# Dense retrieval of a token-mixing stack: half of each pile's transfers moved from SyncE's queue to ScalarE's

## The chip, the cores and the metric

The kernel is one program on one core of a Trainium2 chip. A core has TensorE (matmuls, written PE in the profile, its weight loads PEld), VectorE (DVE), ScalarE (ACT), GpSimd (POOL) and SyncE (SP), each with its own instruction stream, and 16 DMA engines that they share. The metric is the time of one execution on the device in microseconds (us); lower is better.

## The reference

Four sequences of 576 tokens with 64 features pass through eight residual layers. The change touches the second one, a product-key memory. What matters of it:

```python
q = (x @ Wq_pk).reshape(b, n, P, HEADS, DIM_KEY).transpose(2, 0, 1, 3, 4)   # 2 halves, 8 heads
sim = jnp.einsum('pbnhd,pkhd->pbnhk', q, pk_keys)                           # 64 keys per half
scores, idx = jax.lax.top_k(sim, 16)
...
final_scores, pk_idx = jax.lax.top_k(score, 16)          # best 16 of 16 x 16 sums
final_scores = jax.nn.softmax(final_scores, axis=-1)
...
k = jnp.einsum('bnhk,bnhkd->bnhd', kv_scores, keys_table[ind])      # rows of a table of 4096 per head
v = jnp.einsum('bnhk,bnhkd->bnhd', kv_scores, values_table[ind])
```

After that comes causal attention with these `k` and `v`. For each token and head, 16 of 4096 table rows are summed with softmax weights.

## The kernel before

`dense_rows_stage` makes these sums for the 2304 tokens, 18 tiles of 128. Three of the eight heads ("drawn") fetch their rows with indirect DMAs from GpSimd (L978). ScalarE scales each fetched block (L1143) and TensorE sums them (L1034). Five heads are "dense": no row is fetched. The weight of every one of the 4096 table rows is computed and multiplied with the whole table.

The dense work is cut into 25 jobs, numbered 0 to 24: five groups of tiles (2, 4, 4, 4 and 4 tiles, so 256 tokens wide in group 0 and 512 in the others) times five heads. A job has 32 turns, c = 0 to 31; n counts turns over all jobs. In a turn TensorE makes two matmuls from `stack` into PSUM (`spread_chunk`, L1048 and L1049), ScalarE takes the exponential of the second into `E` (L1209), VectorE turns it into `W` by a comparison with the first (L1389), and TensorE multiplies `W` with 128 rows of the table (`weigh_chunk`, L1059, two turns behind). `spread_chunk(n)` waits for `w_made` of turn n - 2, so no engine runs more than two turns ahead.

`stack` is a buffer of two halves, one for each of two jobs in turn. Before job k can begin, its half must be filled from `parts` (the logits, split into three bf16 terms) and `marks` (ranks). `pile(k)` on SyncE does this with 32 DMAs of 64 KB (32 KB in group 0) in two sets of 16: s = 0 for the upper 64 partitions, s = 1 for the lower. Each reads 16 partitions and writes four slots of them. TensorE waits in `spread_chunk` at c = 0 for all 32.

In what order things happen is written out by hand as turn numbers. `turn_at(k)` is 4, but 19 when the next job belongs to the next group, since its marks are ready late. In job k the logits of job k + 1 are transposed at `turn_at(k)`, split on ScalarE at + 1 (`split_hi`, L1155) and + 4 (`split_mid`, L1159) and on VectorE at + 2 and + 5 (`split_lo`, L1371, which counts `lo_made`). SyncE's `pile(k + 1)` stands at + 6. So an ordinary pile is issued from c = 10, and the piles for jobs 5, 10, 15 and 20 from c = 25 of the job before. The pile of job 0 is issued before the turns begin; there ScalarE, after `split_mid(0)`, scales one draw, copies it out, and copies the projections and similarities of tile 3. All that ends with a table load for the exponential of turn 0.

VectorE also has to choose the top rows for the tiles of the next group (`choose`), in pieces spread over the turns. The last group has none of these pieces. ScalarE's other work (scales, copies) stands behind the exponential of its turn.

Of the kernel before, what the change touches and what calls it, by code (L numbers as in the profile page):

```python
# [131 lines left out]
def rows_of(ap, n):  # L132

    return ap.unsqueeze(1).to_broadcast([ap.shape[0], n, *ap.shape[1:]])
# [647 lines left out]
KEYS = 64  # L782
# [6 lines left out]
CHUNKS = KEYS // 2  # L789
# [8 lines left out]
def dense_rows_stage(nc, core, I, norm, kept, later):  # L798
# [7 lines left out]
    with Stage(nc, "pk") as at:  # L806
# [7 lines left out]
        stack = at.sb("stack", [P, 2, CHUNKS // 2, BANK], BF16)  # L814
# [17 lines left out]
        marks = at.sb("marks", [P, 2, DENSE_HEADS, BANK], BF16)  # L832
# [55 lines left out]
        def turn_at(k):  # L888

            return TURN_AT if k + 1 < len(jobs) and jobs[k + 1][0] == jobs[k][0] else LAST_TURN_AT  # L890
# [13 lines left out]
        with nc.Block() as block:  # L904
            @block.sync
            def _(sp):
                def load(k):
                    if k >= 2:
                        sp.wait_ge(acc_done, CHUNKS * (k - 1))
                    sp.dma_start(kv[:, k % 2, :, :].rearrange("p c n -> p (c n)"), I["kv"][jobs[k][1]]  # L910
                                 ).then_inc(kv_landed[k % 2], 16)

                def pile(k):
                    g, h = jobs[k]
                    N, b = width(k), k % 2
                    sp.wait_ge(lo_made, k + 1)
                    sp.wait_ge(marks_copied, 2 * first_tile[g + 1])
                    if k >= 2:
                        sp.wait_ge(x_made, CHUNKS * (k - 1))
                    for s in range(2):  # L920
                        for u in range(4):
                            lo = s * KEYS + 16 * u
                            for j in range(4):
                                of = parts[lo:lo + 16, b, j, 0:N] if j < 3 else marks[lo:lo + 16, g % 2, h, 0:N]
                                at_row = s * KEYS + 16 * j
                                slots = range(16)[4 * u:4 * u + 4] if s == 0 else range(16)[u::4]
                                sp.dma_start(stack[at_row:at_row + 16, b, slots.start:slots.stop:slots.step, 0:N],
                                             rows_of(of, 4)).then_inc(piled[b], 16)

                def store(k):  # L930
                    g, h = jobs[k]
                    sp.wait_ge(acc_copied, k + 1)
                    sp.dma_start(kept[h, :, first_tile[g] * P:first_tile[g + 1] * P], made[:, k % 2, 0:width(k)]
                                 ).then_inc(stored[k % 2], 16)

                def store_drawn(m):
                    t, j = draws[m]
                    sp.wait_ge(drawn_copied, m + 1)
                    sp.dma_start(kept[DENSE_HEADS + j, :, t * P:(t + 1) * P], drawn_out[:, m % 2, :]).then_inc(drawn_stored[m % 2], 16)

                load(0)
                sp.wait_ge(spread_made, 1)
                load(1)
                for m in range(first_drawn - 1):
                    store_drawn(m)
                pile(0)
                store_drawn(first_drawn - 1)
                for n in range(total):
                    k, c = n // CHUNKS, n % CHUNKS
                    if k and c == 3:  # L950
                        store(k - 1)
                        if k + 1 < len(jobs):
                            load(k + 1)
                    if k + 1 < len(jobs) and c == turn_at(k) + 6:
                        pile(k + 1)
                    if n - DRAWN_AFTER in draw_at:
                        store_drawn(draw_at[n - DRAWN_AFTER])
                store(len(jobs) - 1)
                for s in range(2):
                    sp.wait_ge(stored[s], 16 * len(range(s, len(jobs), 2)))  # L960
                    sp.wait_ge(drawn_stored[s], 16 * len(range(s, len(draws), 2)))
# [143 lines left out]
            def _(act):  # L1105
# [51 lines left out]
                def split_mid(k):  # L1157
                    act.wait_ge(left_made, k + 1)
                    nc.scalar.activation(parts[:, k % 2, 1, 0:width(k)], left[:, 0:width(k)], ACT.Copy).then_inc(mid_made, 1)  # L1159

                def copy_out(k):
                    act.wait_ge(acc_done, CHUNKS * (k + 1))
                    if k >= 2:
                        act.wait_ge(stored[k % 2], 16 * (k // 2))
                    nc.scalar.activation(made[:, k % 2, 0:width(k)], ps[:, 4, 0:width(k)], ACT.Copy).then_inc(acc_copied, 1)
# [29 lines left out]
                log_sums(0)  # L1195
                split_hi(0)
                split_mid(0)
                for r in range(TOP):
                    scale_drawn(first_drawn - 1, r)
                copy_drawn(first_drawn - 1)  # L1200
# [3 lines left out]
                for n in range(total):  # L1204
                    k, c = n // CHUNKS, n % CHUNKS
                    act.wait_ge(x_made, n + 1)
                    if n >= 2:
                        act.wait_ge(w_made, n - 1)
                    nc.scalar.activation(E[:, n % 2, 0:width(k)], ps[:, 2 + n % 2, 0:width(k)], ACT.Exp).then_inc(e_made, 1)  # L1209
                    if k and c == 1:  # L1210
                        copy_out(k - 1)
                    if n - 1 in project_at:
                        copy_pk(project_at[n - 1])
                    for side in range(2):
                        if n - 3 * (side + 1) - 1 in project_at:
                            copy_sims(project_at[n - 3 * (side + 1) - 1], side)
                    if n in exp_at:
                        exp_top(exp_at[n])
                    if n in log_at:
                        log_sums(log_at[n])  # L1220
                    if n - 1 in mark_at and mark_at[n - 1][1] in (3, DENSE_HEADS - 1):
                        copy_marks(mark_at[n - 1][0], mark_at[n - 1][1] // 4)
                    for q in range(DRAW_TURNS):
                        if n - q in draw_at:
                            for r in range(TOP // DRAW_TURNS):
                                scale_drawn(draw_at[n - q], q * (TOP // DRAW_TURNS) + r)
                    if n - DRAWN_AFTER in draw_at:
                        copy_drawn(draw_at[n - DRAWN_AFTER])
                    if k + 1 < len(jobs):
                        if c == turn_at(k) + 1:  # L1230
                            split_hi(k + 1)
                        if c == turn_at(k) + 4:
                            split_mid(k + 1)
                copy_out(len(jobs) - 1)

            @block.vector
# [2241 lines left out]
```

## Time and profile before

| | |
|---|---|
| median of 3 runs | 3969.8 us (3969.04 to 3976.51) |
| the profiled execution, its own time | 3980.28 us |
| its span, first to last instruction | 3978.4 us |
| PE matmul busy | 3164.2 us, 80% of the span |
| DVE busy | 2544.7 us, 64% |
| ACT busy | 1359.5 us, 34% |
| POOL busy | 1219.8 us, 31% |
| mean granted TensorE clock | 0.882 |

The span is the part of the execution in which the engines have instructions; 1.9 us of the profiled execution lie outside it. Busy shares are over the whole program; the turns of the dense retrieval run from about 301 to 1822 us of the span. SP has no share, because issuing DMAs is not counted as busy; in a timeline its issues stand as rows of SPq.

### The profile page before, as it was taken

What the parts mean: (1) busy time and instruction counts of PE and PEld (TensorE: products, weight loads), DVE (VectorE), ACT (ScalarE), POOL (GpSimd) and SP (SyncE); (2) the same over time, 40 slices, a digit from 0 to 9 for tenths busy, and PEclk for the clock granted to TensorE, in tenths of its full rate; (3) what the DMA queues carried; (4) which work ended last, traced back from release to release, by engine and by line L of the source; (5) the groups of instructions that cost most, each with busy time, mean ns of one, the idle gap of its engine ahead of it and who ended that gap; (6) DMA issues with size and microseconds to landing.
All of it is one profiled execution on the core that took longest, in us unless ns stands there. A gap on an engine that the chain in (4) does not pass through costs nothing. (4 is left out here: it accounts for less than half of the span.)

```text
span 3978.4 us, 51578 instructions
## 1 busy us (share of the span) xinstructions
PE 3164.2 (80%) x15392; PEld 1929.8 (49%) x15392; DVE 2544.7 (64%) x7294; ACT 1359.5 (34%) x2967; POOL 1219.8 (31%) x1221
## 2 busy tenths in 40 slices
PE   5447769997998998998999878768794743999787
PEld 4335655554554554444555554534573531444363
DVE  3588959987886887454666512265444457999812
ACT  2224444554554455543322210042333224000033
POOL 1077763664664566201000002040000001454400
PEclk8668979999999999999999878978896666999879
DMA  0123334434444344540000100000000004000000
GB/s 8 59 54 89 115 98 107 113 103 95 129 105 107 93 119 102 115 93 24 25 25 22 66 23 0 12 7 4 15 0 2 0 3 106 0 0 0 0 7 6
DMA packets 132981, 204.20 MB, mean 51 GB/s; under 512 B 41614, under 2 KB 101719, under 8 KB 129307
## 3 DMA queue, kind: packets, MB, share of 16 engines
q1 hardware_dynamic: 105115, 144.92, 14.6%
q0 software_dynamic: 27648, 56.68, 5.3%
q8 instruction: 99, 1.62, 0.2%
q14 instruction: 119, 0.97, 0.1%
HBM read 140.86 MB, written 10.03 MB: 38 GB/s over the span
## 5 line engine op out<-in xcount | busy, mean ns | idle before, releaser
L978 POOL DMA_INDIRECT pk_drawn<-in_rows,pk_row_of x864 | 877.5, 1016 | 603.3 <-PE psum L1034 302.5
L1059 PE MATMUL psum<-pk_W,pk_kv 128*128 128x512 f32 (+1 forms) x1600 | 766.0, 561 | 4.4 <-issue 4.3
L1389 DVE SCALAR_TENSOR_TENSOR pk_W<-psum,pk_E 128x512 f32<-128x512 f32 (+1 forms) x800 | 505.8, 632 | 334.5 <-ACT pk_E L1209 319.3
L1209 ACT ACTIVATE pk_E<-psum 128x512 f32<-128x512 f32 (+1 forms) x800 | 442.0, 553 | 742.5 <-PE psum L1049 733.2
L3000 PE MATMUL psum<-tree_w,tree_x 128*128 128x512 bf16 x1728 | 384.5, 381 | 112.1 <-PEq L120 90.7
L1048 PE MATMUL psum<-pk_stack,pk_spread 128*128 128x512 bf16 (+1 forms) x800 | 294.3, 368 | 200.9 <-DVE pk_W L1389 122.7
L1059 PEld LDWEIGHTS psum<-pk_W,pk_kv 128*128 128x128 f32 x1600 | 298.9, 195 | 105.7 <-issue 11.7
L3000 PEld LDWEIGHTS psum<-tree_w,tree_x 128*128 (+1 forms) x1728 | 168.5, 99 | 314.5 <-issue 124.4
L3071 DVE COPY_PREDICATED leaf_acc<-leaf_path,psum 128x512 f32<-128x512 uint32 x468 | 310.9, 728 | 6.2 <-PE psum L3000 3.3
L1049 PE MATMUL psum<-pk_stack,pk_spread 128*128 128x512 bf16 (+1 forms) x800 | 292.3, 365 | 0.0
L1034 PEld LDWEIGHTS psum<-ident,pk_drawn 128*128 128x128 f32 x1728 | 240.6, 204 | 91.8 <-issue 84.6
L1143 ACT ACTIVATE pk_drawn<-pk_drawn,pk_weight 128x128 f32<-128x128 f32 x864 | 272.9, 391 | 29.1 <-DMA pk_drawn<-in_rows,pk_row_of 29.1
L1048 PEld LDWEIGHTS psum<-pk_stack,pk_spread 128*128 128x128 bf16 x800 | 79.5, 99 | 415.5 <-DVE pk_W L1389 312.5
L1034 PE MATMUL psum<-ident,pk_drawn 128*128 128x128 f32 x1728 | 244.0, 288 | 18.7 <-ACT pk_drawn L1143 18.7
L3043 POOL TENSOR_TENSOR leaf_acc<-leaf_acc,leaf_of_level 128x512 f32<-128x512 f32 x90 | 90.6, 1041 | 528.0 <-DVE leaf_acc L3071 528.0
L1671 DVE CUSTOM_DVE_ANT_0 peer_soft_masked<-psum,peer_soft_mask 64x576 f32<-64x576 f32 (+4 forms) x160 | 86.9, 543 | 168.8 <-PE psum L1511 84.4
L1799 POOL MEMSET rpe_act_in<- 9x1152 f32 x1 | 1.0, 1048 | 459.6 <-POOLq L369 459.6
L1016 PEld LDWEIGHTS psum<-pk_ranked,pk_onehot 128*128 128x128 bf16 x1440 | 110.0, 150 | 65.0 <-issue 44.3
L1652 ACT ACTIVATE peer_soft_pT<-psum 128x512 f32<-128x512 f32 x96 | 57.3, 597 | 238.3 <-PE psum L1537 238.3
L1016 PE MATMUL psum<-pk_ranked,pk_onehot 128*128 128x128 bf16 x1440 | 111.6, 235 | 33.6 <-DVE pk_onehot L1315 33.6
L2143 PE MATMUL psum<-rot_x,rot_w 128*85 x480 | 111.6, 382 | 26.6 <-PEq L120 24.9
L1511 PE MATMUL psum<-peer_soft_kv,peer_soft_qT 128*64 128x512 f32 (+4 forms) x320 | 128.6, 503 | 1.9 <-DVE peer_soft_stat L1671 1.9
(576 smaller groups left out, 5369.9 us busy)
## 6 DMA issues: line engine op xcount, KB each, us to landing
pk_kv<-in_kv SPq DMA_DIRECT2D x25, 2048.0 KB, 9.2
pk_stack<-pk_parts SPq DMA_DIRECT2D x480, 64.0 KB
pk_drawn<-in_rows,pk_row_of POOLq DMA_INDIRECT x864
pk_stack<-pk_marks SPq DMA_DIRECT2D x160, 64.0 KB
peer_soft_kv<-peer_kept SPq DMA_DIRECT2D x32, 288.0 KB, 2.7
tree_weights_x<-in_tree_w SPq DMA_DIRECT2D x32, 256.0 KB, 4.5
peer_kept<-pk_made SPq DMA_DIRECT2D x20, 256.0 KB, 2.1
pk_stack<-pk_parts SPq DMA_DIRECT2D x120, 32.0 KB
```

The costliest lines, as they stand in the source:

```text
L978: nc.gpsimd.indirect_dma_start(drawn[:, m % 2, r, :], None, I["rows"][:, :], bass.IndirectOffsetOnAxis(ap=row_of[:, t % 2, j, r:r + 1], ax ...
L1016: last = nc.tensor.matmul(ps[:, 6 + h // 4, h % 4 * P:(h % 4 + 1) * P], onehot[:, (DENSE_HEADS * t + h) % 2, :, :, r], ranked[:, r, :], st ...
L1034: made_now = nc.tensor.matmul(ps[:, 7, at_col:at_col + P], drawn[:, m % 2, r, :], core.ident[:, :], start=(r == 0), stop=(r == TOP - 1))
L1048: nc.tensor.matmul(ps[:, n % 2, 0:N], spread[:, 1, c % 2, :], of, start=True, stop=True)
L1049: nc.tensor.matmul(ps[:, 2 + n % 2, 0:N], spread[:, 0, c % 2, :], of, start=True, stop=True).then_inc(x_made, 1)
L1059: nc.tensor.matmul(ps[:, 4, 0:N], kv[:, k % 2, c, :], W[:, n % 3, 0:N], start=(c == 0), stop=(c == CHUNKS - 1)).then_inc(acc_done, 1)
L1143: nc.scalar.activation(drawn[:, m % 2, r, :], drawn[:, m % 2, r, :], ACT.Copy, scale=weight[:, t % 2, j, r:r + 1]).then_inc(scaled, 1)
L1209: nc.scalar.activation(E[:, n % 2, 0:width(k)], ps[:, 2 + n % 2, 0:width(k)], ACT.Exp).then_inc(e_made, 1)
L1389: nc.vector.scalar_tensor_tensor(W[:, n % 3, 0:width(k)], ps[:, n % 2, 0:width(k)], TOP + 0.5, E[:, n % 2, 0:width(k)], ALU.is_gt, ALU.mul ...
L1511: last = nc.tensor.matmul(ps[0:r, SCORE_BANKS[j], 0:min(w, BANK)], q, k[:, 0:min(w, BANK)], start=True, stop=True)
L3000: last = nc.tensor.matmul(ps[:, n % BANKS, :], x[:, bass.ds(t * P, P)], w[:, c * BANK:(c + 1) * BANK], start=(k == 0), stop=(k == len(prod ...
L3071: ins = nc.vector.copy_predicated(acc[:, u, level + 1, :, :], over(mask.bitcast(U32), D), bank)
```

## The change

SyncE's `pile(k)` keeps the 16 DMAs of s = 0. The 16 of s = 1 are issued by ScalarE on its own queue, in a new function `pile_second(k, u)` of four DMAs each, u = 0 to 3. They stand behind the exponentials at `turn_at(k)` + 8, + 9, + 10 and + 11: behind c = 12 to 15 of an ordinary job and c = 27 to 30 before a new group. For job 0 all 16 stand together between `split_mid(0)` and the scales. Sources, destinations and sizes of the DMAs are the same, and so is what TensorE waits for. ScalarE takes over the three waits of the pile ahead of u = 0.

```diff
-                    for s in range(2):
+                    for s in range(1):
...
-                                slots = range(16)[4 * u:4 * u + 4] if s == 0 else range(16)[u::4]
-                                sp.dma_start(stack[at_row:at_row + 16, b, slots.start:slots.stop:slots.step, 0:N],
+                                sp.dma_start(stack[at_row:at_row + 16, b, 4 * u:4 * u + 4, 0:N],
                                              rows_of(of, 4)).then_inc(piled[b], 16)
...
+                def pile_second(k, u):
+                    g, h = jobs[k]
+                    N, b, lo = width(k), k % 2, KEYS + 16 * u
+                    if u == 0:
+                        act.wait_ge(lo_made, k + 1)
+                        act.wait_ge(marks_copied, 2 * first_tile[g + 1])
+                        if k >= 2:
+                            act.wait_ge(x_made, CHUNKS * (k - 1))
+                    for j in range(4):
+                        of = parts[lo:lo + 16, b, j, 0:N] if j < 3 else marks[lo:lo + 16, g % 2, h, 0:N]
+                        at_row = KEYS + 16 * j
+                        nc.scalar.dma_start(stack[at_row:at_row + 16, b, u:16:4, 0:N], rows_of(of, 4)).then_inc(piled[b], 16)
...
                 split_mid(0)
+                for u in range(4):
+                    pile_second(0, u)
...
                             split_mid(k + 1)
+                        for u in range(4):
+                            if c == turn_at(k) + 8 + u:
+                                pile_second(k + 1, u)
```

## Rows read from the trace of the kernel before

**Rows 1.** The page's costliest groups: busy, mean of one | idle before, its releaser

```profile
L1209 ACT ACTIVATE pk_E<-psum 128x512 f32<-128x512 f32 (+1 forms) x800 | 442.0, 553 | 742.5 <-PE psum L1049 733.2
```

**Rows 2.** Waits of the whole program: us in total, times, longest

```profile
PE psum L1048 <- DMA pk_stack<-pk_marks: 73.0, 5, 19.4
```

**Rows 3.** Timeline, end of job 9: start, length, engine, instruction [idle before]

```profile
902.55 1.88 SPq L927 DMA_DIRECT2D pk_stack<-pk_parts  x3
...
905.89 0.60 ACT L1209 ACTIVATE pk_E<-psum 128x512 f32<-128x512 f32 x1 [1.58 <-PE psum L1049]
...
911.05 0.60 ACT L1209 ACTIVATE pk_E<-psum 128x512 f32<-128x512 f32 x1 [0.69 <-PE psum L1049]
...
922.72 0.59 SPq L927 DMA_DIRECT2D pk_stack<-pk_marks  x1
...
925.34 0.61 PE L1048 MATMUL psum<-pk_stack,pk_spread 128*128 128x512 bf16 x1 [13.47 <-DMA pk_stack<-pk_marks]
```

**Rows 4.** Timeline, end of job 4

```profile
570.39 0.38 ACT L1209 ACTIVATE pk_E<-psum 128x256 f32<-128x256 f32 x1 [0.55 <-PE psum L1049]
...
590.28 0.59 SPq L927 DMA_DIRECT2D pk_stack<-pk_marks  x1
...
592.88 0.61 PE L1048 MATMUL psum<-pk_stack,pk_spread 128*128 128x512 bf16 x1 [19.44 <-DMA pk_stack<-pk_marks]
```

**Rows 5.** Stretches: length, busy us of each engine (instructions), PEclk, DMA share, GB/s

```profile
902.55:923.31 20.76, 9.32 (x39) 4.85 (x37) 4.72 (x7) 3.75 (x7) 13.25 (x15) 0.84 0.67 138
955.00:960.00 5.00, 2.90 (x9) 1.13 (x10) 4.93 (x39) 3.96 (x12) 0.00 (x0) 1.00 0.59 90
```

**Rows 6.** Stretches c = 12 to 15 of jobs 5, 6, 7, 8, 20, 21: exponentials alone

```profile
612.75:619.38 6.63, 2.39 (x4) 1.00 0.68 104
682.02:689.85 7.83, 2.39 (x4) 1.00 0.71 127
748.15:754.96 6.81, 2.35 (x4) 1.00 0.74 152
814.34:820.49 6.15, 2.39 (x4) 1.00 0.67 151
1617.95:1623.10 5.15, 2.39 (x4) 1.00 0.65 100
1668.75:1675.82 7.07, 2.38 (x4) 1.00 0.67 101
```

**Rows 7.** Timeline, a turn of job 24

```profile
1800.21 0.69 DVE L1389 SCALAR_TENSOR_TENSOR pk_W<-psum,pk_E 128x512 f32<-128x512 f32 x1 [0.60 <-ACT pk_E L1209]
...
1801.10 0.10 PEld L1048 LDWEIGHTS psum<-pk_stack,pk_spread 128*128 128x128 bf16 x1 [0.24 <-DVE pk_W L1389]
...
1801.53 0.38 PE L1048 MATMUL psum<-pk_stack,pk_spread 128*128 128x512 bf16 x1
```

**Rows 8.** Timeline, TensorE in job 13

```profile
1179.22 0.39 PE L1048 MATMUL psum<-pk_stack,pk_spread 128*128 128x512 bf16 x1 [2.11 <-DVE pk_W L1389]
...
1179.70 1.91 PE L1059 MATMUL psum<-pk_W,pk_kv 128*128 128x512 f32 x2
```

**Rows 9.** Timeline, before turn 0 of job 0

```profile
277.95 4.76 ACT L1143 ACTIVATE pk_drawn<-pk_drawn,pk_weight 128x128 f32<-128x128 f32 x16
278.08 0.43 DVE L1371 TENSOR_TENSOR pk_parts<-pk_left,pk_parts 128x256 bf16<-128x256 f32 x1 [0.48 <-ACT pk_parts L1159]
...
289.43 1.28 ACT L1209 ACT_TABLE_LOAD   x1
...
295.47 0.95 POOL L978 DMA_INDIRECT pk_drawn<-in_rows,pk_row_of  x1 [0.31 <-issue]
...
301.69 0.38 ACT L1209 ACTIVATE pk_E<-psum 128x256 f32<-128x256 f32 x1 [10.99 <-PE psum L1049]
```

**Rows 10.** Waits between 300 and 590 us

```profile
ACT pk_drawn L1143 <- DMA pk_drawn<-in_rows,pk_row_of: 21.6, 5, 7.1
```

**Rows 11.** Timeline, ScalarE at c = 4 and 5 of job 4

```profile
547.39 1.28 ACT L1143 ACTIVATE pk_drawn<-pk_drawn,pk_weight 128x128 f32<-128x128 f32 x4 [7.07 <-DMA pk_drawn<-in_rows,pk_row_of]
```

## The prediction, made before the changed kernel ran

> **What bounds the kernel now.** I read the page first, for who is busy and who waits in the dense retrieval. ScalarE's exponential [rows 1] is busy 442 us in 800 turns and idle 742.5 us before them, nearly all for TensorE. So ScalarE has time on average. The question is whether it has it where the change spends it.
>
> The list of waits comes next. TensorE waited five times, 73.0 us in all, for a pile to land [rows 2]. There are 25 piles, so 20 are hidden: issued from c = 10, they have 22 turns to land. The five that show are that of job 0 and the four issued from c = 25, ahead of jobs 5, 10, 15 and 20.
>
> The timeline at the end of job 9 shows how such a wait is made [rows 3]. SyncE's first issue starts at 902.55 and its last ends at 922.72 + 0.59 = 923.31. That is 20.76 us for 32 issues, 0.649 us each, one behind the other. The next job's first matmul starts at 925.34, 2.03 us after the last issue ended. In the meantime the exponentials of c = 27 to 31 ran from 905.89 to 911.05, 1.29 us a turn, and TensorE then stood idle for 13.47 us. The end of job 4 is the same, with 19.44 us idle [rows 4]. What binds there is the row of issues.
>
> In ordinary turns the limit is another one: a turn lasts 1.29 us where TensorE and the loop of exponential, `W` and next spread alone set it, and up to some 2 us where VectorE's choosing or TensorE's other products join.
>
> **The price of an issue on ScalarE.** No row shows one. Bounds: at least almost nothing, if ScalarE only hands the transfer on; the nearest row is SyncE's 0.649 us for the same transfers [rows 3], and at most that plus the exponential's 0.60 us per turn [rows 3], if issues do not start until the exponential has ended. I take 0.649 without the addition, since it is the same transfer on the same kind of queue and an instruction stream can hand on while the engine's datapath works. Four issues are then 2.60 us. With 0.05 us to start the exponential, a turn with four issues behind it lasts at least 2.65 us on ScalarE; four such turns last 10.6 us. The next exponential stands behind them in the same stream, VectorE's `W` waits for it, and TensorE's spread and weighing wait for that.
>
> **Ordinary piles, groups 1 to 4.** These are 16 piles: 12 in the three groups with choosing, 4 in the last. They gain nothing, since they were hidden. They cost what 10.6 us exceeds the present length of c = 12 to 15 [rows 6]. Jobs 5 to 8 take 6.63, 7.83, 6.81 and 6.15 us, 27.42 together; jobs 10 to 13 and 15 to 18 repeat them, so 82.3 us in twelve piles against 12 x 10.6 = 127.2, an excess of 44.9. The last group takes 5.15 three times and 7.07 once, 22.5 against 42.4: excess 19.9.
>
> Part of it is absorbed, once per pile. In the plain turn [rows 7] `W` ends at 1800.90, the weight load that waits for it starts 0.20 later, at 1801.10, and ends at 1801.20, and the matmul starts only at 1801.53. So 0.33 us are free. Where a turn lasts 1.7 us instead of 1.29 it is 0.33 + 2 x 0.41 = 1.15. I take 0.8 for the twelve and 0.33 for the four: 44.9 - 9.6 = 35.3, and 19.9 - 1.3 = 18.6. Cost: 53.9 us.
>
> **Ordinary piles in group 0.** Four more, at c = 12 to 15 of jobs 0 to 3. I cost them at nothing, hidden behind GpSimd. ScalarE waited 5 times, 21.6 us in all, for drawn rows there [rows 10], and the longest of these waits, 7.07 us, stands in job 4, behind all four piles [rows 11]. A later ScalarE finds the rows landed. Without that cover they cost at most 10.6 - 5.2 = 5.4 us each, 22 together.
>
> **The four late piles.** SyncE begins as before and is done after 16 issues, at about 902.55 + 10.4 = 912.9. ScalarE issues behind c = 27 to 30. In job 9 the first issue is at 905.94, the last ends 3 x 2.65 + 2.60 us later, at 916.5, and the matmul follows 2.03 us on, at 918.5 instead of 925.34: gain 6.8 us, of which three alike (jobs 9, 14, 19) make 20.5. In job 4 the exponential of c = 27 starts at 570.39; the last issue ends at 581.0 and the matmul starts at 583.0 instead of 592.88: gain 9.9. The slowed turns c = 27 to 30 are inside this sum, as the restart is timed by the last issue. Gain: 30.4 us.
>
> **The first pile.** ScalarE's 16 issues now start when `lo_made` is counted, at 278.08 + 0.43 = 278.51, and end 10.4 us later, at 288.9. The 16 scales that began at 277.95 begin there, 11.0 us late, and everything to the end of the table load (289.43 + 1.28 = 290.71) moves to 301.7. The exponential of turn 0 was at 301.69 [rows 9]. So the pile's wait of 12 us goes and ScalarE's own queue takes its place: gain 0. Late next could be GpSimd: its draw at 295.47 reuses the buffer that these scales' sum reads. The scales, before done at 277.95 + 4.76 = 282.71, are now done at 293.7, which leaves TensorE 1.8 us for the last products. That just fits. If it does not, group 0 moves by the excess, as GpSimd sets its pace.
>
> **TensorE's clock.** In four turns of 2.65 us the matmuls cover about 1.29, half. The rows show both outcomes. The granted clock stayed at 1.00 in a stretch with 2.90 of 5 us busy, 58% [rows 5]; after VectorE kept TensorE idle for 2.11 us, the two weighing matmuls alone took 1.91 us, more than a whole plain turn of 1.29 [rows 3, 8], so they ran at the lower level of 1.2 GHz. A fall costs 1.3 us for each plain turn still run at 1.2 GHz after the issues. Bounds: 0, and two turns in all 16 piles, 42 us. Half busy lies nearer the 58% that did no harm. I take one turn in four piles: 5 us.
>
> **Sum.** 53.9 + 5 - 30.4 = 28.5, so 29 us slower. The profiled execution took 3980.3 us, 1.9 of it outside the span and untouched; it becomes 4009. The median of the runs lies 10.5 us lower, and the forecast with it: 3969.8 + 29 = 3999 us.
>
> **Rivals.**
>
> Issuing costs ScalarE little. Then the exponentials keep their pace and nothing is lost at the 16 piles. The late piles are then bound by the DMA engines: they were 0.67 busy over 20.76 us [rows 5], which is 13.9 us of work, so the pile lands no sooner than 902.55 + 13.9 + 2.0 = 918.5, again 6.8 us early. Gain 30 us, 3940 us. The point from which it decides: every us of the loaded turn counts 16 x 4 times at the ordinary piles and 4 x 4 times at the late ones, 80 in all, so 28.5 us are gone when the turn is 0.36 shorter, at 2.29 us or 0.56 us per issue. For it: a DMA needs no datapath of ScalarE. Against: SyncE, which does nothing else, needs 0.649. The Trainium skill, "DMA: Bandwidth & Descriptors", section "Issuing engines are not separate DMA queues", says that issuing from several engines only saves time on the sequencer, usually small beside the DMA. By that rule this rival would hold, and both its halves: little cost, and a gain that the shared engines limit. The trace agrees with the shared engines and not with "small", as 32 issues filled 20.76 us. Chance 0.20.
>
> It nearly balances, with 0.54 to 0.58 us per issue: within 8 us of before. Chance 0.10.
>
> ScalarE issues only after its exponential has ended. A turn is then 2.60 + 0.65 = 3.25 us; 0.6 x 80 = 48 us more, 4047 us. Chance 0.10.
>
> The clock falls at every pile. Then 42 instead of 5: 4036 us. For it: 2.11 us of idleness sufficed in job 13. Chance 0.10. The Trainium skill has the rule in "TensorE: Matmul & The Clock Gate", section "HAM oscillation — how this bites in real kernels": idle gaps between bursts of matmuls throttle the clock and every burst starts slow.
>
> Both queues share what makes an issue slow. While both issue, each would take 1.3 us per DMA. ScalarE's 16 would then take about 6 us longer in each of 20 piles, 120 us more: 4119 us. Chance 0.05.
>
> The change does nothing is true for the first pile alone, and is in the sum.
>
> **Range and chances.** The forecast's own case, 0.60 to 0.70 us per issue and few falls, has 0.45 and gives 3978 to 4020. A change within 0.2%, 8 us, cannot be told from none. Slower by more: 0.45 + 0.10 + 0.10 + 0.05 = 0.70. Same: 0.10. Faster: 0.20. For 8 in 10 the range goes up to 4045, which takes in the falls of the clock and most of the serial case, and down to 3953, which takes in the balance and the near end of the first rival (-8 to -30). What is left out is half of that, 0.10, and about 0.09 above.
>
> **What the profile after would show.** Rows of ACTq for the pile with about 0.65 us each. Exponentials at c = 12 to 16 of ordinary jobs 2.65 us apart, 10.6 us for four, in jobs 5 to 8 and 20 to 23 alike. TensorE's waits for `pk_stack` down from 73 us to about 20, the one before turn 0 near zero. The next jobs' first matmul about 2 us after ScalarE's last issue. No new wait on GpSimd. Turn 0 of job 0 at about 301.7 us. The prediction is wrong if an issue on ScalarE takes under 0.56 us, and too low if weighing matmuls take 1.9 us behind the piles or if SyncE's issues become longer while ScalarE issues too.

## The result, and the profile after

The change made the kernel slower. Median of four runs 4024.4 us (4010.4 to 4031.9), against 3973.2 (3969.0 to 3981.0) for the kernel before: ratio 1.0122, 95% interval 1.0092 to 1.0151. A ratio in this document is worked out from all runs of both kernels, and so is not exactly the quotient of the two medians. The forecast was 3999, so the direction and the range held, and the median lies 25 us above the forecast. The profiled execution is nearer: 4020.7 us against 3980.3, a difference of 40.4 where the sum said 28.5. The medians differ by 51; the four runs of the changed kernel alone span 21 us, and one of the experiments below asks whether the rest has a place. One execution of the study was disturbed, the profiled one of the variant that keeps ScalarE busy, at 4581.6 us with a granted clock of 0.71; it is left out of that variant's time and ratio.

The time is found in one stretch, from the exponential of turn 0 to the last one: 1519.8 us before, 1559.7 after, 39.9 more. Measured from each job's first exponential to the next job's, the difference divides as follows:

| jobs | forecast, us | measured, us |
|---|---|---|
| ordinary piles, groups 1 to 3 (12) | +35.3 and the clock | +39.7 |
| ordinary piles, last group (4) | +18.6 | +18.7 |
| both with the clock's 5 | +58.9 | +58.4 |
| ordinary piles, group 0 (4) | 0 | +1.9 |
| late piles (4), jobs 4, 9, 14, 19 | -30.4 | -20.3 (-8.0, -4.2, -3.8, -4.2) |
| sum | +28.5 | +40.0 |

The page's group of the exponential (lines moved: L1209 is now L1223), which answers to [rows 1]:

```profile
L1223 ACT ACTIVATE pk_E<-psum 128x512 f32<-128x512 f32 (+1 forms) x800 | 440.7, 552 | 778.9 <-PE psum L1048 694.4
```

ScalarE is as busy as before. Its idle time ahead of the exponential grew by 36 us while the part put down to TensorE shrank by 39: issues are not counted as busy, so they show as idleness that TensorE did not cause. Two views show the price. First the pile's issues on ScalarE over the whole program: line, queue, count, then minimum, median and maximum in ns.

```profile
L1171 ACTq DMA_DIRECT2D pk_stack<-pk_parts x300: 592/617/1140, 288.3 to 1809.7; - x150
L1171 ACTq DMA_DIRECT2D pk_stack<-pk_marks x100: 617/619/2073, 290.6 to 1810.4; - x100
```

Then one loaded turn, the timeline of job 22:

```profile
1755.70 0.60 ACT L1223 ACTIVATE pk_E<-psum 128x512 f32<-128x512 f32 x1 [2.32 <-PE psum L1048]
1755.71 1.89 ACTq L1171 DMA_DIRECT2D pk_stack<-pk_parts  x3
1756.33 0.69 DVE L1406 SCALAR_TENSOR_TENSOR pk_W<-psum,pk_E 128x512 f32<-128x512 f32 x1 [2.23 <-ACT pk_E L1223]
1757.08 0.39 PE L1047 MATMUL psum<-pk_stack,pk_spread 128*128 128x512 bf16 x1 [0.90 <-DVE pk_W L1406]
1757.64 0.62 ACTq L1171 DMA_DIRECT2D pk_stack<-pk_marks  x1
1758.36 0.60 ACT L1223 ACTIVATE pk_E<-psum 128x512 f32<-128x512 f32 x1 [2.06 <-PE psum L1048]
```

The first issue starts 0.01 us after its exponential starts, not after it ends (over all 96 loaded turns the median is 0.05 us); the last ends at 1758.26, and the next exponential starts at 1758.36. The turn is 2.66 us. The matmul for the next exponential had started at 1757.08 and its partner followed, so the "waits for TensorE" on the last row is the order of events, and ScalarE's queue is what was late.

The exponentials c = 12 to 15 of jobs 5, 6, 7, 8, 20 and 21, the stretches of [rows 6] (length, exponentials' busy time, granted clock, DMA share, GB/s):

```profile
616.90:627.80 10.90, 2.39 (x4) 1.00 0.98 173
689.51:701.40 11.89, 2.39 (x4) 1.00 0.95 194
758.77:770.64 11.87, 2.39 (x4) 1.00 1.04 184
827.78:839.60 11.82, 2.39 (x4) 1.00 0.97 208
1649.33:1660.49 11.16, 2.39 (x4) 1.00 0.97 171
1705.92:1716.23 10.31, 2.38 (x4) 1.00 0.92 178
```

They were 5.15 to 7.83 us and are 10.3 to 11.9, alike with choosing and without. The granted clock is 1.00 in all six. The DMA share, 0.65 to 0.74 before, is 0.92 to 1.04 now that two queues feed the engines.

The end of job 9, which answers to [rows 3]:

```profile
924.26 1.88 SPq L926 DMA_DIRECT2D pk_stack<-pk_parts  x3
...
927.60 0.60 ACT L1223 ACTIVATE pk_E<-psum 128x512 f32<-128x512 f32 x1 [1.58 <-PE psum L1048]
...
927.77 0.61 ACTq L1171 DMA_DIRECT2D pk_stack<-pk_parts  x1
...
933.98 0.67 SPq L926 DMA_DIRECT2D pk_stack<-pk_marks  x1
...
937.78 0.62 ACTq L1171 DMA_DIRECT2D pk_stack<-pk_marks  x1
...
942.83 0.61 PE L1047 MATMUL psum<-pk_stack,pk_spread 128*128 128x512 bf16 x1 [6.90 <-DMA pk_stack<-pk_marks]
```

ScalarE's sixteen issues run from 927.77 to 938.40, 10.63 us, as the sum had it (10.56). But the matmul follows 4.43 us after the last, not 2.03. From SyncE's first issue to the matmul it is 18.57 us, against 22.79 before. In jobs 4, 14 and 19 the matmul comes 6.8, 4.5 and 4.8 us after ScalarE's last issue. Whole stretch and the two pieces at its end (length, busy us of PE, PEld, DVE, ACT and POOL, granted clock, DMA share, GB/s; in the two later ones the same columns):

```profile
924.26:942.83 18.57, 9.45 (x38) 4.68 (x38) 4.73 (x7) 3.75 (x7) 11.66 (x13) 0.96 0.87 159
930.00:935.00 5.00, 2.77 (x9) 1.06 (x9) 1.38 (x2) 1.19 (x2) 2.98 (x4) 1.00 1.06 201
935.00:938.40 3.40, 0.93 (x3) 0.10 (x1) 0.69 (x1) 0.60 (x1) 2.68 (x3) 1.00 1.13 176
```

The same stretch of the kernel before, from SyncE's first issue to the matmul. [rows 5] end at the last issue, 2.03 us earlier.

```profile
902.55:925.34 22.79, 9.32 (x39) 4.85 (x38) 4.72 (x7) 3.75 (x7) 14.98 (x16) 0.81 0.68 140
```

Share times length is the engines' work: 0.68 x 22.79 = 15.5 us before and 0.87 x 18.57 = 16.2 us after, other traffic of the stretch included in both.

The waits for a pile within the dense retrieval, where [rows 2] had 73.0 us in five:

```profile
PE psum L1047 <- DMA pk_stack<-pk_marks: 20.9, 3, 7.2
PE psum L1048 <- DMA pk_stack<-pk_marks: 9.7, 1, 9.7
```

Four waits, 30.6 us, and none ahead of turn 0. There ScalarE's own queue has taken the wait's place, the answer to [rows 9]:

```profile
287.81 0.43 DVE L1388 TENSOR_TENSOR pk_parts<-pk_left,pk_parts 128x256 bf16<-128x256 f32 x1 [0.48 <-ACT pk_parts L1158]
288.27 2.35 ACTq L1171 DMA_DIRECT2D pk_stack<-pk_parts  x3
...
298.70 0.63 ACTq L1171 DMA_DIRECT2D pk_stack<-pk_marks  x1
299.44 4.78 ACT L1142 ACTIVATE pk_drawn<-pk_drawn,pk_weight 128x128 f32<-128x128 f32 x16 [11.67 <-issue]
...
310.69 1.28 ACT L1223 ACT_TABLE_LOAD   x1
311.99 0.38 ACT L1223 ACTIVATE pk_E<-psum 128x256 f32<-128x256 f32 x1
```

Turn 0 is at 311.99 instead of 301.69, but `split_lo`, ahead of everything that was changed, already came 9.73 us later in this execution (287.81 against 278.08). That is not the change's: in the profiled executions of the variants below, but for the one that keeps ScalarE busy, it came anywhere from 272.92 to 287.85, at either end of the range in kernels that leave this part alone. Counted from `split_lo`, turn 0 moved by 0.6 us.

### The profile page after: what moved, and what is told of

Its sections match the earlier page's. It is cut to its first block and busy times, and to the rows that moved or that the text cites. A ratio compares the mean times of both kernels' runs of the same rounds, so it can differ in the third digit from the quotient of the medians.

```text
span 4018.8 us, 51437 instructions
## 1 busy us (share of the span) xinstructions
PE 3156.2 (79%) x15226; PEld 1923.1 (48%) x15392; DVE 2546.8 (63%) x7294; ACT 1358.9 (34%) x2967; POOL 1217.0 (30%) x1221
## 3 DMA queue, kind: packets, MB, share of 16 engines
q1 hardware_dynamic: 73115, 121.30, 11.1%
## 5 line engine op out<-in xcount | busy, mean ns | idle before, releaser
L1223 ACT ACTIVATE pk_E<-psum 128x512 f32<-128x512 f32 (+1 forms) x800 | 440.7, 552 | 778.9 <-PE psum L1048 694.4
L1047 PE MATMUL psum<-pk_stack,pk_spread 128*128 128x512 bf16 (+1 forms) x710 | 259.1, 365 | 206.2 <-DVE pk_W L1406 179.8
L1048 PE MATMUL psum<-pk_stack,pk_spread 128*128 128x512 bf16 (+1 forms) x800 | 291.7, 365 | 29.8 <-DVE pk_W L1406 15.6
```

The lines of the kernel that those rows point to most:

```text
L1047: nc.tensor.matmul(ps[:, n % 2, 0:N], spread[:, 1, c % 2, :], of, start=True, stop=True)
L1048: nc.tensor.matmul(ps[:, 2 + n % 2, 0:N], spread[:, 0, c % 2, :], of, start=True, stop=True).then_inc(x_made, 1)
```

## The experiments

All ratios are to the kernel before, run on the same chip between the runs of the variants. "Stretch" is turn 0 to the last exponential against 1519.8 us; "late" is what jobs 4, 9, 14 and 19 add to that together. Each variant is an edit of the kernel before, and where it says `pile_second` it has the new function of the change. Where a variant builds on another one, the diff shown is against that one. Diffs are cut to the lines that matter, with `...` for lines left out.

**Late piles alone.**

```diff
-                    for s in range(2):
+                    for s in range(1 if k and jobs[k][0] != jobs[k - 1][0] else 2):
...
+                        for u in range(4):
+                            if c == turn_at(k) + 8 + u and jobs[k + 1][0] != jobs[k][0]:
+                                pile_second(k + 1, u)
```

> ScalarE issues its half only for the four late piles (before jobs 5, 10, 15, 20); SyncE issues all 32 of every other pile. Theory (an issue on ScalarE lengthens the turn that it stands behind to 2.65 us, which costs where the pile was hidden and pays where it was not): the loss of about 58 us at the ordinary piles goes, the gain of about 20 us at the late ones stays. From turn 0 to the last exponential the stretch is 1500 us, 20 shorter than before; the time is about 20 us below the kernel before (-0.5%). Rival (the second queue disturbs the transfers and the matmuls wherever it is used): less than 5 us gained, or slower than before.

**Ordinary piles alone**: the same with both comparisons turned round.

```diff
+                    for s in range(1 if k and jobs[k][0] == jobs[k - 1][0] else 2):
...
+                            if c == turn_at(k) + 8 + u and jobs[k + 1][0] == jobs[k][0]:
```

> The other part alone: ScalarE issues its half for the ordinary piles of all groups, SyncE issues all of the late ones and the first. Theory: all of the loss, none of the gain: the stretch from turn 0 to the last exponential is 58 to 62 us longer than before, the time about 60 us above the kernel before (+1.5%), more than the whole change. Rival (the late piles are where the time goes): at most as slow as the whole change, +1.2%.

Measured: late alone 3960.2 us, 0.9932 (0.9910 to 0.9954), stretch -19.3, late -18.0 (-4.1, -4.0, -4.7, -5.1). Ordinary alone 4034.4 us, 1.0131 (1.0111 to 1.0151), stretch +60.0, of it +40.9 in groups 1 to 3, +18.1 in the last and +2.8 in group 0. The two halves sum to +40.7 in the stretch where the whole change has +39.9. So the change is a gain of 20 us and a loss of 60, and in this stretch nothing else. In the four variants of this study that leave the ordinary piles alone, the jobs of groups 1 to 3 together lie within 2 us of the kernel before, single jobs up to 5 us from it; finer than that these sums do not tell.

**The whole change, but two issues behind each of eight exponentials** for ordinary piles. The number of issues on ScalarE is the same; only the load of a turn changes, from four issues to two.

```diff
...
+                            else:
+                                for v in range(2):
+                                    if c == turn_at(k) + 8 + 2 * u + v:
+                                        pile_second(k + 1, u, range(2 * v, 2 * v + 2))
```

> As the change, but in ordinary piles two issues stand behind each of eight exponentials (c = 12 to 19) instead of four behind each of four. The same 16 transfers on the same queue. Theory (what costs is how far a turn's issues exceed the turn): two issues take 1.3 us, about the plain turn of 1.29 and less than most, so nearly all of the 58 us goes; what stays is up to 0.1 us per turn, 5 to 10 us, and the gain of 20 at the late piles: 10 to 20 us below the kernel before. Rival (the price is per issue or per transfer on the second queue, wherever it stands): as slow as the change, +40 to +50 us.

Measured: 3967.1 us, 0.9959 (0.9943 to 0.9975). Stretch -23.6: late -19.2, ordinary piles of groups 1 to 3 -3.6, of the last group +0.8, group 0 -1.7. The six stretches again:

```profile
608.96:615.59 6.63, 2.39 (x4) 1.00 0.86 166
674.98:683.04 8.06, 2.39 (x4) 1.00 0.82 175
744.29:751.35 7.06, 2.35 (x4) 1.00 0.96 185
810.41:817.07 6.66, 2.39 (x4) 1.00 0.81 194
1595.60:1601.56 5.96, 2.39 (x4) 1.00 0.87 165
1647.02:1654.46 7.44, 2.38 (x4) 1.00 0.79 150
```

They are 0.00 to 0.81 us longer than in [rows 6], where the change made them 3.2 to 6.0 us longer, and the little is taken back later in the job. So the loss of the ordinary piles goes when no turn holds more than two issues: two, 1.3 us, fit into a turn. The transfers come half as fast here too, at a DMA share of 0.79 to 0.96, so this alone does not tell ScalarE's time from the load of the DMA engines. The next experiment does.

**No DMA moved, ScalarE made busy in the same turns.** Five copies of 512 columns, whose results nobody reads, behind the same four exponentials of every ordinary job; SyncE issues all piles as before.

```diff
+                        if jobs[k + 1][0] == jobs[k][0] and c in range(turn_at(k) + 8, turn_at(k) + 12):
+                            for v in range(5):
+                                ...
+                                nc.scalar.activation(spare[:, spares[0] % 6, :], core.xnT[:, 0:BANK], ACT.Copy).then_inc(spare_made, 1)
```

> The kernel before with all DMAs on SyncE, and on ScalarE behind the exponentials of c = 12 to 15 in each ordinary job five copies of 128x512 into a scratch tile that nothing reads, about 0.51 us apart, so 2.55 us of ScalarE's time in place of four issues (2.60). It adds work and leaves none out. Theory (ScalarE's time alone is the price, the second queue and its transfers are not): turns of about 3.1 us, since copies cannot overlap the exponential as issues do, so the loss is that of the ordinary piles plus 0.5 x 64: 75 to 95 us over the kernel before. Rival (contention of the two queues is a large part of the loss): less than 45 us over.

Measured: 4061.4 us, 1.0213 (1.0190 to 1.0237), 82 us more than before (76 to 94 by the interval). From its profiled execution only the pace of ScalarE's own stream is used here (ACT rows of the timeline):

```profile
736.76 0.60 ACT L1212 ACTIVATE pk_E<-psum 128x512 f32<-128x512 f32 x1 [0.69 <-PE psum L1052]
737.26 2.70 ACT L1241 ACTIVATE pk_spare<-xnT 128x512 bf16<-128x512 f32 x5
739.86 0.58 ACT L1212 ACTIVATE pk_E<-psum 128x512 f32<-128x512 f32 x1
```

A loaded turn is 3.10 us here, 0.44 more than the 2.66 of the changed kernel. Over 16 piles of four turns that is 28 us on top of the measured 58.4, so 87 us, inside the interval. ScalarE being taken explains the loss by itself, to within that interval of some 9 us either way; no contention of DMAs and no sharing between queues is needed for the bulk of it.

**Late piles alone, ScalarE two turns earlier** (from c = 25, as SyncE).

```diff
-                            if c == turn_at(k) + 8 + u and jobs[k + 1][0] != jobs[k][0]:
+                            if c == turn_at(k) + 6 + u and jobs[k + 1][0] != jobs[k][0]:
```

> As the kernel with only the late piles shared, but ScalarE's sixteen issues begin behind c = 25 instead of c = 27. Theory (with two queues the 16 DMA engines are the bound of a late pile: they showed a share above 1.0 and the matmul came 4.4 us after ScalarE's last issue instead of 2.0): ScalarE's last issue comes about 4 us earlier, the next job's first matmul at most 2 us earlier, and follows the last issue by 6 us or more. Rival (the row of issues on ScalarE is the bound): the matmul comes 4 us earlier per late pile and the distance of 4.4 us stays.

**Late piles alone, a quarter of the bytes** in the piles for jobs 10, 15 and 20: both queues copy 128 of the 512 columns of each DMA, so those jobs weigh with stale logits for the rest.

```diff
...
+                    if k in (10, 15, 20):
+                        N = N // 4
...
```

> As the kernel with only the late piles shared, but the transfers of the piles before jobs 10, 15 and 20 move 128 of 512 columns; the other columns of the buffer are left as they were, so those three jobs compute with old data in them. The same 32 issues, a quarter of the bytes. Theory (the DMA engines bound the shared late pile): the matmul follows ScalarE's last issue by about 2 us again, and the gain of a late pile rises from 4 to 5 us to the 6.8 us of the issues alone. Rival (the distance of 4.4 us is the price of a completion on ScalarE's queue): it stays at 4.4 us.

Measured, ScalarE earlier: 3947.1 us, 0.9933 (0.9910 to 0.9956), late -27.5. In job 9 SyncE starts at 902.41, ScalarE's last issue ends at 913.39, and the matmul comes at 918.49. Its stretches up to and from the last issue:

```profile
902.41:913.39 10.98, 8.34 (x35) 4.02 (x33) 2.65 (x4) 1.96 (x4) 5.91 (x7) 1.00 0.98 177
913.39:918.49 5.10, 1.67 (x5) 0.50 (x5) 1.98 (x3) 1.68 (x3) 3.88 (x5) 1.00 0.96 176
```

The engines' share is near 1.0 from the first issue to the landing, and the pile takes 16.1 us. Against the variant that starts ScalarE at c = 27, the last issue ends 3.0 us sooner after SyncE's first (14.0 to 11.0) and the matmul comes 2.7 us sooner (18.8 to 16.1), 5.1 us after the last issue. Neither size that was expected of the engines' limit held: the earlier start was worth more and the distance grew less. This is seen in the traces alone: the ratios of the two variants are alike, 0.9933 and 0.9932. For the change it means that both counted, the engines partly idle while SyncE issued alone for 3.5 us (share 0.53), and near full afterwards (1.02 while ScalarE issued).

Measured, fewer bytes: one execution, 3949.7 us. Two rows of the end of job 9, and the stretch of ScalarE's issues:

```profile
908.83 0.62 ACTq L1174 DMA_DIRECT2D pk_stack<-pk_marks  x1
911.25 0.61 PE L1050 MATMUL psum<-pk_stack,pk_spread 128*128 128x512 bf16 x1 [4.17 <-DMA pk_stack<-pk_marks]
```

```profile
898.94:909.45 10.51, 6.16 (x18) 2.14 (x16) 2.77 (x4) 2.39 (x5) 6.59 (x7) 1.00 0.40 84
```

With the issues as far apart as before but the engines 0.40 busy, the matmul follows the last issue by 1.80 us (1.30 and 1.35 in jobs 14 and 19). These jobs gained 7.0, 7.8 and 8.5 us, where the issues alone had been forecast to give 6.8. So the distance of 4.4 us in the changed kernel is transfers still queued in the engines. It is not a fixed price of completion, and not a price of ScalarE's queue.

**TensorE waits in pieces, SyncE issues all.** The lower half goes first, and at c = 0 TensorE waits for it and for the four DMAs of slots 0 to 3 (20 of 32), then for four more at each of c = 8, 16 and 24, on semaphores of their own.

```diff
-                    for s in range(2):
+                    for s in (1, 0):
...
-                        pe.wait_ge(piled[k % 2], 16 * 32 * (k // 2 + 1))
+                        pe.wait_ge(piled[k % 2], 16 * 20 * (k // 2 + 1))
+                    elif c % 8 == 0:
+                        pe.wait_ge(piled_rest[k % 2][c // 8], 16 * 4 * (k // 2 + 1))
```

> ScalarE issues nothing. SyncE issues the set s = 1 first and then s = 0, and TensorE waits at c = 0 for the first 20 transfers only, and at c = 8, 16 and 24 for four more each, on semaphores of their own. Theory (a late pile is bound by SyncE's row of issues, 0.649 us each, and TensorE needs only 20 of 32 to begin): each late pile's wait falls by 12 x 0.649 = 7.8 us, 31 us in four, with no price in any turn: 3948 us against 3979, the stretch from turn 0 to the last exponential about 30 us shorter. Rival (the engines' backlog, not the issues, sets the start): 10 us or less.

**The same, and ScalarE issues eight of a late pile**, the four each of u = 2 and u = 3, behind c = 26 and 27.

```diff
+                        for u in range(2, 4):
+                            if c == turn_at(k) + 5 + u and jobs[k + 1][0] != jobs[k][0]:
+                                pile_second(k + 1, u)
```

> As the kernel that waits in pieces, and for the four late piles ScalarE issues eight of the set s = 1, four behind c = 26 and four behind c = 27. Theory: TensorE then needs twelve issues of SyncE (7.8 us) and eight of ScalarE (5.2 us, from c = 26), which end about when job 9's last turns do; the idle time of 13 to 19 us falls to 2 or 3, less 1 to 3 us for the two loaded turns: 11 to 14 us gained per late pile, 50 us in all, 3930 us. Rival (the loaded turns and the busy engines take the gain back): no better than waiting in pieces alone.

Measured: pieces 3946.6 us, 0.9923 (0.9907 to 0.9939), late -32.9. Without any second queue this gains more at the late piles than the change did. In every variant in pieces the first pile, too, let TensorE begin about 7.5 us sooner (turn 0 came 16 us after `split_lo`, where it was 23.6), but job 0 then took 5 to 7 us longer, so little of that is left. Shared 3935.5 us, 0.9906 (0.9888 to 0.9925), late -35.2, where 50 were expected. What fell short is in the queue's rows: ScalarE's issues in the late piles were longer, and the two loaded turns of job 9 took 3.35 and 4.71 us.

```profile
L1175 ACTq DMA_DIRECT2D pk_stack<-pk_parts x24: 607/775/1619, 571.6 to 1548.8; - x24
L1175 ACTq DMA_DIRECT2D pk_stack<-pk_marks x8: 927/1190/1437, 574.7 to 1549.9; - x8
```

**Two issues behind each of four exponentials** (c = 25 to 28) instead of four behind two; the rest as the last one. And **the same with SyncE's order changed**: it begins with the first four DMAs of the upper half, then its eight of the lower, then the rest of the upper.

```diff
-                            if c == turn_at(k) + 5 + u and jobs[k + 1][0] != jobs[k][0]:
+                            if c == turn_at(k) + 6 + v and jobs[k + 1][0] != jobs[k][0]:
+                                pile_second(k + 1, 2 + v // 2, range(v % 2 * 2, v % 2 * 2 + 2))
```

```diff
-                    for s in (1, 0):
-                        for u in range(2 if s and k and jobs[k][0] != jobs[k - 1][0] else 4):
+                    late = k > 0 and jobs[k][0] != jobs[k - 1][0]
+                    for s, us in ((0, range(1)), (1, range(2 if late else 4)), (0, range(1, 4))):
+                        for u in us:
```

> As the kernel that waits in pieces and shares eight issues, but ScalarE's eight stand two behind each of c = 25 to 28 instead of four behind each of c = 26 and 27. Theory (what a turn's issues exceed the turn by is the price): the loaded turns of 3.4 and 4.7 us fall to about 2.2 and less, the pile still lands about when the job ends; 3 us more gained in each of the jobs 9, 14 and 19 and 2 in job 4, 10 us below the four-by-two kernel, about 3925 us. Rival (issues become longer, 0.8 to 1.2 us, whenever both queues write the lower partitions at once, so that two do not fit a turn either): no better than the four-by-two kernel within 4 us.

> As the kernel with two behind each of c = 25 to 28, but SyncE begins every pile with the four transfers of s = 0, u = 0, so that for 2.6 us the two queues write different halves of the partitions. Theory of the halves (an issue is longer than 0.65 us only while both queues write the same half): ScalarE's first four issues take 0.62 to 0.65 us each, the last four 0.8 to 1.2. Rival (it is the load on the DMA engines, whichever half): ScalarE's first four take as long as in the other kernel. The time is the same within 5 us either way.

Measured, two behind four: 3944.5 us, 0.9929 (0.9913 to 0.9946), late -31.3, where 3925 was expected. Its issues were longer on both queues. One ACTq row and one SPq row of the end of job 9:

```profile
903.63 1.66 ACTq L1175 DMA_DIRECT2D pk_stack<-pk_parts  x1
```

```profile
903.30 3.74 SPq L928 DMA_DIRECT2D pk_stack<-pk_parts  x3
```

Measured, upper half first: 3932.4 us, 0.9903 (0.9884 to 0.9922), late -43.7 (-10.7, -11.1, -11.7, -10.3). The same rows there:

```profile
896.76 0.59 ACTq L1176 DMA_DIRECT2D pk_stack<-pk_parts  x1
```

```profile
895.91 1.93 SPq L929 DMA_DIRECT2D pk_stack<-pk_parts  x3
```

The time was expected to stay within 5 us and fell by 12. ScalarE's first four issues were expected to be short and the last four long; all eight were short, 5.3 to 5.8 us together in each late pile, where the variant before had 7.7 to 8.7. Its median is the lowest of the study, 42 us below the kernel before and 92 below the changed one; four behind two, at 3935.5 us, is too near to be told from it by the times, and only the late piles of the traces (-43.7 against -35.2) set them apart. Its matmul after job 9 comes 12.17 us after SyncE's first issue (893.34 to 905.51), against 22.79 before.

**As two behind four, with ScalarE's rows in another order.** The variant that starts with the lower half again, but ScalarE issues j = 2 and 3 before j = 0 and 1, so that it doesn't write the same 16 partitions at the same time as SyncE.

```diff
-                                pile_second(k + 1, 2 + v // 2, range(v % 2 * 2, v % 2 * 2 + 2))
+                                pile_second(k + 1, 2 + v // 2, ((2, 3), (0, 1))[v % 2])
```

> As the variant in pieces with two issues behind each of four exponentials (SyncE begins with the lower half), with one difference: ScalarE issues j = 2 and 3 of each u first and then j = 0 and 1, so it does not write the same 16 partitions of the stack at the same time as SyncE, while both still read and write the lower half. Theory: issues lengthen when both queues write the same 16 partitions in step. Then ScalarE's issues fall back to a median of 0.61 to 0.65 us for parts (0.87 in step), the late piles gain about 40 us instead of 31, and the median is about 3934 us. Rival: what lengthens them is that both work in the lower half, or simply that both issue at once: issues stay at a median above 0.75 us and the median time at about 3944 us.

Measured: 3944.1 us, 0.9919 (0.9898 to 0.9940), late -32.4. The theory falls: the issues of parts were not shorter but, if anything, longer.

```profile
L1175 ACTq DMA_DIRECT2D pk_stack<-pk_parts x24: 607/1125/1604, 560.0 to 1543.1; - x24
```

**The first pile alone.** The changed kernel with `range(2 if k else 1)` in `pile` and without the calls in the turns.

```diff
-                    for s in range(2):
+                    for s in range(2 if k else 1):
...
+                for u in range(4):
+                    pile_second(0, u)
```

> The first pile alone is shared: ScalarE issues its 16 DMAs of the lower half between split_mid(0) and the scales, and all other piles are SyncE's as in the kernel before. Theory: it costs almost nothing, as the pile's wait before turn 0 is replaced by ScalarE's own queue. Turn 0's exponential comes 24 us after the split_lo of job 0, against 23.6 in the kernel before, group 0 adds up to 2 us by its scales being late, and the median is within 4 us of the kernel before. Rival: the medians of the two kernels that share the first pile lay about 11 us further up than their stretch from turn 0 to the last exponential explains (+51.2 against +39.9, and -12.2 against -23.6), while in the variants that leave the first pile alone the two agree within 4 us, but for the one in pieces. If that is the first pile's doing, the median here is 8 to 12 us above the kernel before, and turn 0 comes later by such an amount.

Measured, in twelve runs against seventeen: 3977.2 us, 0.9993 (0.9979 to 1.0008). Turn 0 came 24.2 us after `split_lo`, where it was 23.6. The theory holds and the rival falls: the interval allows at most 3 us of loss, not the 8 to 12 of the rival. The 11 us by which two medians lay above their stretch have no place in this trace and are, as far as these runs tell, the spread of the executions.

## Why the prediction was right in direction and 12 us short

**Price of an issue: right.** 0.617 us for a transfer of parts and 0.619 for one of marks (medians), where 0.649 was taken; with the gaps between them a loaded turn is 2.66 us, where 2.65 was taken. Both ends of the bound fell. The issues are not cheap, so the first rival and the balance are out. They run beside the exponential, starting 0.01 us after it starts in the turn shown, so the serial rival is out too. The Trainium skill, "DMA: Bandwidth & Descriptors", section "Issuing engines are not separate DMA queues", says that issuing from several engines saves only the sequencer's time, usually small beside the DMA. The part about shared engines holds to the point of deciding the late piles (share 0.96 to 1.13). "Small" did not hold here: the time of issuing was the loss of 58 us.

**Ordinary piles, groups 1 to 4: the sum right, its parts less so.** 58.4 us against 58.9. In groups 1 to 3 a stretch of four turns lasted 11.45 us on average, not 10.6: the first loaded turn took 2.98 on average and the other three 2.82, as some issues were longer (24 of these 192 took over 0.70 us, one 1.35). That excess, 55.0 instead of 44.9, was offset by more absorption behind it, 1.3 us a pile instead of 0.8. The last group's excess was 20.7 (19.9) and its absorption 0.5 (0.33). The clock's 5 us were not there. The granted clock was 1.00 in the six stretches, in which the profile has TensorE 0.68 to 0.89 busy, not half. From c = 12 to 23 it was below 1.00 in two of the 16 jobs (5 and 16), as in two (5 and 15) of the kernel before. That also puts out the rival of a fall at every pile. So the five stood in for four missing elsewhere, and that the sum agrees within 0.5 us is luck; the spread of these sums is larger.

**Group 0: nearly right.** Costed at nothing, +1.9 us. The cover held: ScalarE's waits for drawn rows [rows 10] fell from 21.6 us in five to 14.5 in four.

**First pile: right.** 0 was forecast; by itself it measured 1.0 us, with an interval that holds zero, and turn 0 moved by 0.6 us.

**Late piles: the step that failed.** 30.4 us forecast, 20.3 measured. The step is "the matmul follows 2.03 us on": it took the distance from the last issue to the matmul from a pile that one queue had fed, with the engines 0.67 busy. In job 9 ScalarE's issues came at the forecast pace, but 32 issues in 14 us instead of 21 raised the engines' share to 1.06 and 1.13, and the distance in job 9 became 4.43 us, 2.4 more, nearly all of the 2.6 that this job gained less. The other three gained 1.9 to 3.0 less, with distances of 4.5 to 6.8 us and a row of issues of 10.9 to 11.6. Fewer bytes brought it to 1.3 to 1.8. The engines' bound had been worked out in the first rival, as 13.9 us of work plus 2.0, but only as a floor under that case. As a floor it was good: it puts the matmul 15.9 us after SyncE's first issue, and the variant that fed the engines from both queues at once had it at 16.1. (The 13.9 leave out the last 2.03 us; up to the matmul the work is 15.5 us before, 16.2 in the change and 15.7 in that variant, nearly the same.) The forecast case needed a check of how much work is left in the engines when the last issue ends.

**Both queues sharing what makes an issue slow** had a chance of 0.05 and hardly appeared in the change, whose issues have a median of 0.62 us and only a few longer ones. In three variants issues did become longer, single ones over three times the price, so the mechanism, whatever it is, exists under another order of transfers.

**The waits for `pk_stack`** were to be about 20 us and are 30.6; the 10 above are the same error. No new wait of GpSimd appeared.

## What to carry to other kernels

Issuing a DMA takes time in the stream of the engine that issues, here 0.62 us each; on an engine inside a tight loop it is free only up to the slack of one turn. Sixteen issues put four to a turn cost 3.6 us a pile, and two to a turn nothing that could be seen. Where a transfer is hidden already, moving its issue has nothing to gain, so move only the ones that are waited for. When a second queue shortens the issuing, ask next whether the engines keep up, and whether the consumer needs all of it: waiting for 20 of 32 DMAs gained 33 us at the late piles without a second queue.

## What the runs showed of the hardware that was not expected

ScalarE starts issuing DMAs 0.01 us (median 0.05) after the exponential ahead of them has started, but the next exponential waits until the last issue is out (1758.26 to 1758.36).

The DMA share of a stretch can read above 1.0 (1.06, 1.13), so a share of 1.0 is not yet a proof that the engines can take no more.

The length of an issue depends on the order in which two queues write. While both began with the lower half, issues on ScalarE took a median of 0.78 to 0.87 us for parts and 1.11 to 1.19 for marks, single ones up to 2.1 (four behind two, and two behind four). When SyncE began with four DMAs of the upper half, the medians were 0.61 and 0.63:

```profile
L1176 ACTq DMA_DIRECT2D pk_stack<-pk_parts x24: 592/609/1082, 572.7 to 1548.2; - x24
L1176 ACTq DMA_DIRECT2D pk_stack<-pk_marks x8: 614/634/880, 575.3 to 1548.8; - x8
```

That the order does it is shown, by all four late piles of each trace. It is not that both queues write the same 16 partitions in step: with ScalarE's order turned the issues were as long. Nor is it enough that both work in the lower half, as in the short case SyncE's eight issues of the lower half (from 895.91 us) still overlap ScalarE's (to 899.50). What it is stays open.
